# Additions behind the scores, the fourth product behind the expansions, and a recast first stage, in a four-layer graph network on one core

## The chip, the cores and the metric

The kernel runs on one core of one Trainium2 chip, in one launch. The metric is the device time of that launch in microseconds (us). Three executions of the kernel before gave 4064.07, 4064.95 and 4068.35 us; the median is 4064.95 us.

## The reference

Four graph layers act one after the other on the same graph: 3125 nodes with 256 features, 53125 edges sorted by destination, and in every layer a normalised, rectified copy `h` of `x` is worked on and the result is added to `x`.

```python
h = relu(layernorm(x)); x = x + segment_sum(w_e * (h @ W)[dst], src)         # layer 0
h = relu(layernorm(x)); x = x + sum_r blockmm(segment_sum(w_e * h[src], (r, dst)), W_r)
h = relu(layernorm(x)); x = x + transformer(h)      # scores Q[dst].K[src], softmax per dst, V[src]
h = relu(layernorm(x)); x = x + gat(h)              # scores s1[src]+s2[dst], leaky, softmax, Wh[src]
return x
```

Layers 2 and 3 are attention over the edges that arrive at a node: a score for each edge and each of 8 heads, a softmax over the edges of one destination, and a weighted sum of 256 values of the edge's source. In layer 2 a score is a dot product of 32 values per head, in layer 3 it is the sum of one value of the source and one of the destination.

## The kernel before, in words

`stages` (L1619) lists the parts of the program; each is closed by a barrier of all engines, so no work of one runs in the next. `constants_and_edges` loads the edges and builds the tables of edge tiles, `add_by_source` is layer 0, `collect`, `layer1_in` and `sum_relations` are layer 1, `layer2_in`, `attend` under the tag t2 and `transformer_rest` are layer 2, and `layer3_in`, `attend` under the tag t3 and `last_layer_out` are layer 3.

**The first stage.** SyncE (SP) issues ten loads: for each of `src`, `dst`, type, weight, and `dst` shifted by one edge (`nextn`), one load of 127 rows of 416 edges and one of the last, shorter row (L350 to L354). VectorE waits for all ten (L373), casts them and checks the order of the edges. In a second block SP loads the layer's weight and `x` (L424 to L426), VectorE takes the moments of `x` (`moments_on_vector`, L142 to L158), bins the edges (L517), counts them in 25 bins (L528), and turns the counts into places (L536 to L560) with small TensorE products into `p_col`. GpSimd then gathers blocks of edges (L392), TensorE transposes them, and VectorE makes the tables that every later stage reads (L565 to L615). Beside that, TensorE and ScalarE run layer 0's projection `h @ W` over 26 tiles, two at a time (L398 to L418 and L446 to L469); in TensorE's queue this loop stands ahead of the small products of `p_col`.

**`attend` (L1103).** Edges come in 112 groups of four tiles of 128 edges. A step `k` of the loop does several things on five engines, for different groups:

- GpSimd gathers the source rows of a group into one of 8 slots (L1204). A slot is free again when the four products of the group that held it are done.
- VectorE compares destinations for group k+1 (L1317, `oht`), scores group k (t2: L1411 and L1414; t3: one small addition, L1417), frees the index of that slot (L1412, L1418), weights the values of group k-5 by their softmax factors (L1427), and adds the four products of group k-6 to `acc` (L1377); it also does parts of the softmax of four groups together, in the steps with k % 4 equal to 0 (two scans, and the `chain` of ten small instructions, L1330 to L1355) and 1 (L1392 to L1399). In steps with k % 4 equal to 2 a rescaling of one tile of `acc` (L1369) comes ahead of the additions.
- TensorE makes the four products of group k-6 (L1243) into three banks `pM`, expands the destination's features for group k+1 by four products with `oht` (L1216, `pE`; 256 columns in t2, 8 in t3), and transposes the softmax's small tables (L1227 to L1262).
- ScalarE makes one-hot matrices for the products (L1300, L1304) and the exponentials; SP loads destinations and marks.

The order within a step is that in which each engine's `work` is written. On VectorE it is: comparison, the additions of k-6, softmax parts, score of k, `chain`, weighting of k-5. On TensorE: scores transposed, four products of k-6, expansions of k+1, the other softmax transposes. A product needs the weighting that VectorE issued one step earlier, an addition needs its product, and a product needs its bank to be emptied by the third addition before it.

Of the kernel before, what the change touches and what calls it, by code (L numbers as in the profile page):

```python
# [14 lines left out]
ACT = mybir.ActivationFunctionType  # L15
# [5 lines left out]
P = 128  # L21
N = 3125
D = 256
# [53 lines left out]
def build(nc, x, src, dst, edge_type_8, edge_weight, L0_gnn_weight, L1_gnn_weight, L2_gnn_Wq, L2_gnn_Wk,  # L77
# [18 lines left out]
    with top:  # L96
# [177 lines left out]
        def constants_and_edges():  # L274

            with ExitStack() as c:
# [19 lines left out]
                p_out = (p_own_s, p_own_d)  # L296
# [11 lines left out]
                w0 = sb(c, "w0", [P, 2, D])  # L308
                stats = sb(c, "stats0", [NP, NTP, 6])
                h = sb(c, "h0", [NP, 2, D])  # L310
                hT = sb(c, "hT0", [P, 2, 2, NP])
                s_w0, s_st, s_sq, s_mom, s_acc, s_zero = (
                    sem(c, "e_" + n) for n in "w0 st sq mom acc zero".split())
                h_made, turned, hT_made, made, taken = ([sem(c, f"e_{n}{s}") for s in range(2)]
                                                        for n in "h_made turned hT_made made taken".split())
# [5 lines left out]

                with nc.Block() as block:
# [40 lines left out]
                    def _(dve):  # L363
# [5 lines left out]
                        go(v.memset(typn[:, :], 0))  # L369
                        go(v.memset(one[:, :], 1.0))  # L370
                        v.memset(wgt[:, :], 0.0).then_inc(s_load, 1)
                        dve.wait_ge(s_load, 1)
                        dve.wait_ge(s_in, 16 * 10)  # L373
# [11 lines left out]
                with nc.Block() as block:  # L385
# [11 lines left out]
                    def _(act):  # L397
                        for s in range(2):  # L398
                            act.sem_inc(hT_made[s], 1)
                            act.sem_inc(taken[s], 1)  # L400
                        act.wait_ge(s_sq, 1)
                        nc.scalar.activation(rstd[:, :], rstd[:, :], ACT.Sqrt).then_inc(s_sq, 1)
                        act.wait_ge(s_mom, 1)

                        with act.Fori(0, NTP // 2) as it:
# [1244 lines left out]
```

## Time and profile before

The profiled execution took 4064.15 us, of which 4062.4 us are the span from its first to its last instruction.

| what | from the page |
|---|---|
| TensorE busy (products) | 2531.2 us, 62% |
| VectorE busy | 2313.0 us, 57% |
| GpSimd busy | 2096.3 us, 52% |
| ScalarE busy | 1020.6 us, 25% |
| TensorE's granted clock, mean | 0.724 |

A group of equal instructions has a line with its count, its busy time, the idle time of its engine just ahead of it, and what ended most of that. A granted clock of 1.00 is 2.4 GHz and 0.50 is 1.2 GHz; a stretch between has both. No engine is busy for the whole of the program, and stages have different limits, so a stage is read by itself.

### The profile page before, as it was taken

The page shows a single profiled execution, that of the slowest core. Times are in us where ns is not written, and L with a number is a line of the kernel's source. Part 1 is how long each engine was busy: PE and PEld are TensorE (multiplying, and loading weights), DVE is VectorE, ACT ScalarE, POOL GpSimd, SP SyncE. Part 2 cuts the span into 40 slices and gives each one's busy share as a digit, 9 for nine tenths or more (in the row PEclk, how much of TensorE's full clock was granted, in tenths as well). Part 3 has the DMA queues.
Part 4 walks back from the last instruction along what each step waited for, and adds up shares of the span by engine and source line. Part 5 has one row for each costly group of instructions (what it writes and reads, how often), then busy time and mean ns, then how long its engine had stood idle before and what let it go on. Part 6 is the DMA issues. An engine that isn't in the chain of part 4 may idle for free. (4 is left out here: it accounts for less than half of the span.)

```text
span 4062.4 us, 49442 instructions
## 1 busy us (share of the span) xinstructions
PE 2531.2 (62%) x8612; PEld 1804.2 (44%) x8613; DVE 2313.0 (57%) x5258; ACT 1020.6 (25%) x2645; POOL 2096.3 (52%) x1798
## 2 busy tenths in 40 slices
PE   1466666666095666647666666666573677777774
PEld 0344444444043444434444444444363465555553
DVE  2454444444334555553777777777635366666665
ACT  1232222222030000002222222222363332333231
POOL 0188888888206777742444444443000465565651
PEclk9776666666596776678888888888786765666666
DMA  2477777776653333324555555554000444444442
GB/s 98 137 107 102 102 102 103 102 101 86 152 242 118 105 105 105 104 73 156 170 159 161 162 161 162 160 163 127 21 0 8 135 124 114 121 119 119 117 116 59
DMA packets 258740, 475.10 MB, mean 117 GB/s; under 512 B 47708, under 2 KB 151430, under 8 KB 255366
## 3 DMA queue, kind: packets, MB, share of 16 engines
q0 software_dynamic: 142144, 298.04, 34.1%
q1 hardware_dynamic: 116550, 176.60, 13.3%
q14 instruction: 35, 0.29, 0.0%
q8 instruction: 11, 0.18, 0.0%
HBM read 360.15 MB, written 114.31 MB: 117 GB/s over the span
## 5 line engine op out<-in xcount | busy, mean ns | idle before, releaser
L1005 POOL DMA_INDIRECT partial<-msg,idx x440 | 712.9, 1620 | 178.1 <-DMA partial<-msg,idx 79.6
L1204 POOL DMA_INDIRECT t3rows<-wh_table,t3idx x448 | 490.1, 1094 | 556.1 <-DVE t3idx L1430 244.7
L1204 POOL DMA_INDIRECT t2rows<-kv_table,t2idx x448 | 451.2, 1007 | 570.0 <-PE t2pM L1243 264.5
L1058 POOL DMA_INDIRECT g1msg<-rel_table,g1idx x440 | 417.7, 949 | 322.0 <-DVE g1idx L1095 188.3
L1071 PE MATMUL g1pM<-g1msg,g1oh 128*128 128x256 f32 x880 | 338.8, 558 | 227.9 <-DMA g1msg<-rel_table,g1idx 166.0
L1243 PE MATMUL t3pM<-t3rows,t3oh 128*128 128x264 f32 x896 | 393.2, 613 | 118.1 <-DVE t3rows L1427 118.1
L968 PE MATMUL pE<-table,join 128*128 x880 | 380.4, 601 | 100.2 <-ACT join L981 97.2
L1243 PE MATMUL t2pM<-t2rows,t2oh 128*128 128x264 f32 x896 | 321.7, 519 | 166.0 <-DVE t2rows L1427 166.0
L1071 PEld LDWEIGHTS g1pM<-g1msg,g1oh 128*128 128x128 f32 x880 | 239.2, 282 | 327.9 <-DVE acc L1084 256.8
L1243 PEld LDWEIGHTS t3pM<-t3rows,t3oh 128*128 128x128 f32 x896 | 260.1, 304 | 199.2 <-issue 122.9
L1084 DVE TENSOR_TENSOR acc<-acc,g1pM 128x256 f32 x440 | 185.1, 421 | 247.6 <-PE g1pM L1071 188.9
L1377 DVE TENSOR_TENSOR acc<-acc,t3pM 128x264 f32 x448 | 192.3, 429 | 231.8 <-PE t3pM L1243 201.5
L1243 PEld LDWEIGHTS t2pM<-t2rows,t2oh 128*128 128x128 f32 x896 | 212.8, 254 | 240.8 <-issue 175.4
L968 PEld LDWEIGHTS pE<-table,join 128*128 128x128 f32 x880 | 216.5, 288 | 222.9 <-issue 203.6
L1377 DVE TENSOR_TENSOR acc<-acc,t2pM 128x264 f32 x448 | 192.3, 429 | 193.3 <-PE t2pM L1243 149.8
L961 PE MATMUL pJ<-same,ohw 128*128 128x128 f32 x880 | 173.5, 358 | 175.3 <-DVE ohw L934 174.3
L1216 PE MATMUL t2pE<-table,t2oht 128*128 x896 | 254.6, 434 | 25.0 <-DVE t2oht L1317 15.8
L961 PEld LDWEIGHTS pJ<-same,ohw 128*128 128x128 f32 x880 | 147.2, 253 | 242.2 <-DVE ohw L934 238.0
L945 DVE TENSOR_TENSOR idx<-where,spare 128x4 int32<-128x4 f32 x110 | 18.0, 164 | 415.9 <-DMA partial<-msg,idx 415.7
L987 ACT ACTIVATE msg<-pE 128x256 f32<-128x256 f32 x440 | 168.6, 383 | 291.6 <-PE pE L968 284.2
L1216 PEld LDWEIGHTS t2pE<-table,t2oht 128*128 128x128 f32 x896 | 196.1, 225 | 86.4 <-issue 51.2
L1216 PEld LDWEIGHTS t3pE<-table,t3oht 128*128 128x128 f32 x896 | 176.4, 275 | 36.9 <-issue 20.5
(334 smaller groups left out, 3940.6 us busy)
## 6 DMA issues: line engine op xcount, KB each, us to landing
t2bl<-ldst_seq SPq DMA_DIRECT2D x112, 256.0 KB, 5.4
t3bl<-ldst_seq SPq DMA_DIRECT2D x112, 256.0 KB, 4.0
bs<-src_seq SPq DMA_DIRECT2D x110, 256.0 KB, 3.9
rel_table<-ry SPq DMA_DIRECT2D x26, 1024.0 KB, 3.8
partial<-acc SPq DMA_DIRECT2D x4, 3328.0 KB
part<-partial SPq DMA_DIRECT2D x4, 3200.0 KB, 22.7
t2rows<-kv_table,t2idx POOLq DMA_INDIRECT x448, 3.7
t3rows<-wh_table,t3idx POOLq DMA_INDIRECT x448, 2.8
```

The lines of the kernel that those rows point to most:

```text
L945: v.tensor_tensor(idx[:, q % R0, :], where[:, :], spare[:, :], ALU.add).then_inc(idx_made, 1)
L961: ins = nc.tensor.matmul(pJ[q % 2][:, i * P:(i + 1) * P], ohw[:, q % 2, i, :], same[:, q % 2, i, :], start=True, stop=True)
L968: nc.tensor.matmul(pE[n % 2][:, 0:D], join[:, q % 2, i * P:(i + 1) * P], table[:, bass.ds(own[i], 1), :], start=True, stop=True).then_inc( ...
L987: nc.scalar.activation(msg[:, q % R0, i, :], pE[n % 2][:, 0:D], ACT.Copy).then_inc(messaged, 1)
L1005: nc.gpsimd.indirect_dma_start(partial, bass.IndirectOffsetOnAxis(ap=idx[:, q % R0, i:i + 1], axis=0), msg[:, q % R0, i, :], None, compute ...
L1058: nc.gpsimd.indirect_dma_start(msg[:, q, i, :], None, rel_table, bass.IndirectOffsetOnAxis(ap=idx[:, q, i:i + 1], axis=0)).then_inc(filled ...
L1071: nc.tensor.matmul(product(q, i), oh[:, q * G + i, :], msg[:, q, i, :], start=True, stop=True).then_inc(summed, 1)
L1084: v.tensor_tensor(at, at, product(q, i).unsqueeze(1), ALU.add).then_inc(added, 1)
L1204: nc.gpsimd.indirect_dma_start(rows[:, k, i, :], None, table_of, bass.IndirectOffsetOnAxis(ap=idx[:, k, i:i + 1], axis=0)).then_inc(gather ...
L1216: ins = nc.tensor.matmul(pE[k % 2][:, i * front:(i + 1) * front], oht[:, k % 2, i * P:(i + 1) * P], table[:, bass.ds(own[i], 1), 0:front], ...
L1243: nc.tensor.matmul(product(g, i), oh[:, g % 4, i, :], rows[:, g, i, front:wide], start=True, stop=True).then_inc(summed, 1)
L1377: v.tensor_tensor(a, a, product(k - LAG, i).unsqueeze(1), ALU.add).then_inc(added, 1)
```

## The change

There are three parts.

1. In `attend`, VectorE's block of rescaling and four additions moves from right behind the comparison to behind the score (and ahead of `chain` and the weighting). On TensorE the first three products stay where they were, the softmax transposes follow, then the expansions, and the fourth product comes last. Both t2 and t3 use this function.
2. The five edge arrays are loaded in three pieces: 112 rows, 15 rows and the last row; `nextn` goes through ScalarE's queue. The weight and `x` of layer 0 are loaded right behind them instead of in the second block.
3. Layer 0's projection leaves `constants_and_edges`. A new first stage `begin` runs `constants_and_edges` and then the general `project` (L655) that later layers use. The moments are taken behind `block_of`, while the blocks are gathered. The stores of the tables go through ScalarE's queue, and the wait for the zeroed `partial` (`s_zero`) gets a block of its own behind the projection.

The first fence is the order of VectorE in a plain step of t3 before: `t3oht` is the comparison, `own_d` the tile numbers, `t3pM` the products' banks, `t3sc` the score, `t3idx` the freed index, and the last row is the weighting.

```order
L1317 TENSOR_SCALAR t3oht<-t3bl,iota_p 128x512
...
L882 TENSOR_LOAD own_d
...
L1377 TENSOR_TENSOR acc<-acc,t3pM1 128x264
...
L1377 TENSOR_TENSOR acc<-acc,t3pM2 128x264
...
L1377 TENSOR_TENSOR acc<-acc,t3pM0 128x264
...
L1377 TENSOR_TENSOR acc<-acc,t3pM1 128x264
...
L1417 TENSOR_TENSOR t3sc<-t3rows,t3pE1 128x4x8
...
L1418 COPY t3idx<-src_idx 128x4
...
L1427 TENSOR_TENSOR t3rows<-t3rows,t3pcols 128x4x264
```

And the same step in the changed kernel:

```order
L1300 TENSOR_SCALAR t3oht<-t3bl,iota_p 128x512
...
L1384 TENSOR_TENSOR t3sc<-t3rows,t3pE1 128x4x8
...
L1385 COPY t3idx<-src_idx 128x4
...
L859 TENSOR_LOAD own_d
...
L1401 TENSOR_TENSOR acc<-acc,t3pM1 128x264
...
L1401 TENSOR_TENSOR acc<-acc,t3pM2 128x264
...
L1401 TENSOR_TENSOR acc<-acc,t3pM0 128x264
...
L1401 TENSOR_TENSOR acc<-acc,t3pM1 128x264
...
L1410 TENSOR_TENSOR t3rows<-t3rows,t3pcols 128x4x264
```

The score and the index have moved ahead of the four additions; nothing is added or dropped.

On TensorE, the row of a step of t3 with k % 4 equal to 0, before (`t3pE` is the expansion, one of four alike, and `t3top_of` the transposed ends of the scans):

```order
L1243 MATMUL t3pM2<-t3rows,t3oh 128x264
...
L1243 MATMUL t3pM0<-t3rows,t3oh 128x264
...
L1243 MATMUL t3pM1<-t3rows,t3oh 128x264
...
L1243 MATMUL t3pM2<-t3rows,t3oh 128x264
...
L882 TENSOR_LOAD own_d
...
L1216 MATMUL t3pE1<-table,t3oht 128x8
...
L1250 MATMUL t3pB<-ident,t3top_of 1x128 x2
```

And in the changed kernel:

```order
L1221 MATMUL t3pM2<-t3rows,t3oh 128x264
...
L1221 MATMUL t3pM0<-t3rows,t3oh 128x264
...
L1221 MATMUL t3pM1<-t3rows,t3oh 128x264
L1229 MATMUL t3pB<-ident,t3top_of 1x128 x2
...
L859 TENSOR_LOAD own_d
...
L1193 MATMUL t3pE1<-table,t3oht 128x8
...
L1221 MATMUL t3pM2<-t3rows,t3oh 128x264
```

The fourth product now has the transposes and the four expansions ahead of it.

The loads, in the first block:

```diff
                     def _(sp):
-                        last = (P - 1) * EC
                         sp.wait_ge(s_load, 1)
-                        for a, to in ((src, srcn), (dst, dstn), (edge_type_8, typn), (edge_weight, wgt)):
-                            sp.dma_start(to[0:P - 1, :], a[0:last].rearrange("(p e) -> p e", e=EC)).then_inc(s_in, 16)
+                        for a, to in ((dst, dstn), (src, srcn), (edge_type_8, typn), (edge_weight, wgt)):
+                            sp.dma_start(to[0:even, :], a[0:even * EC].rearrange("(p e) -> p e", e=EC)).then_inc(s_in, 16)
+                            sp.dma_start(to[even:P - 1, :], a[even * EC:last].rearrange("(p e) -> p e", e=EC)).then_inc(s_in, 16)
                             sp.dma_start(to[P - 1:P, 0:E - last], a[last:E].rearrange("(p e) -> p e", p=1)).then_inc(s_in, 16)
 
-                        sp.dma_start(nextn[0:P - 1, :], dst[1:last + 1].rearrange("(p e) -> p e", e=EC)).then_inc(s_in, 16)
-                        sp.dma_start(nextn[P - 1:P, 0:E - last - 1], dst[last + 1:E].rearrange("(p e) -> p e", p=1)).then_inc(s_in, 16)
+                        sp.wait_ge(s_set, 1)
+                        sp.dma_start(w0[:, :, :], L0_gnn_weight.rearrange("(k p) n -> p k n", p=P)).then_inc(s_w0, 16)
+                        sp.dma_start(X[:, 0:NF, :], x[0:NF * NP, :].rearrange("(t p) f -> p t f", p=NP)).then_inc(s_x, 16)
+                        sp.dma_start(X[0:LAST, NF, :], x[NF * NP:N, :]).then_inc(s_x, 16)
+
+                    @block.scalar
+                    def _(act):
+                        act.wait_ge(s_load, 1)
+                        act.dma_start(nextn[0:even, :], dst[1:even * EC + 1].rearrange("(p e) -> p e", e=EC)).then_inc(s_in, 16)
+                        act.dma_start(nextn[even:P - 1, :], dst[even * EC + 1:last + 1].rearrange("(p e) -> p e", e=EC)).then_inc(s_in, 16)
+                        act.dma_start(nextn[P - 1:P, 0:E - last - 1], dst[last + 1:E].rearrange("(p e) -> p e", p=1)).then_inc(s_in, 16)
 
                     @block.tensor
```

The moments behind `block_of`, and the new first stage:

```diff
                         v.tensor_scalar(block_of[:, :], block_f[:, :], float(EC - 1), None, ALU.min).then_inc(s_off, 1)
+                        dve.wait_ge(s_x, 32)
+                        moments_on_vector(dve, X, stats, s_st, s_sq, go)
                         go(v.tensor_copy(own_d[:, :], p_own_d[0:1, 0:ET]))
                         go(v.tensor_copy(own_rep[:, :], p_own_d[:, 0:ET]))
                         for i in range(4):
```

```diff
+        def begin():
+
+            with ExitStack() as c:
+                w0 = sb(c, "w0", [P, 2, D])
+                s_w0, s_zero = sem(c, "w0_in"), sem(c, "zero_in")
+                constants_and_edges(w0, s_w0, s_zero)
+                with nc.Block() as block:
+                    @block.tensor
+                    def _(pe):
+                        pe.wait_ge(s_w0, 16)
+
+                def put(who, eng, it, s, pO, made, taken, stored):
+                    if who == "act":
+                        eng.wait_ge(made[s], it + 2)
+                        nc.scalar.activation(table[:, bass.ds(it * 2 + s, 1), :].rearrange("p t f -> p (t f)"),
+                                             pO[s][0:NP, 0:D], ACT.Copy).then_inc(taken[s], 1)
+                project("d0", whole(w0), D, 1, put, copies=1)
+                with nc.Block() as block:
+                    @block.sync
+                    def _(sp):
+                        sp.wait_ge(s_zero, 16 * G0)
 
         def whole(wt):
```

TensorE's step:

```diff
+                                def add_up(i):
+
                                     n = (k - LAG) * GA + i
                                     need(pe, added, NA * GA, it, n - (1 if g == 0 and i < 2 else 2))
                                     nc.tensor.matmul(product(g, i), oh[:, g % 4, i, :], rows[:, g, i, front:wide],
                                                      start=True, stop=True).then_inc(summed, 1)
-                            if exists(it, k + 1):
-                                expand(it, k + 1)
+
+                                for i in range(GA - 1):
+                                    add_up(i)
                             if c4 == 0 and softmax_of_last:
                                 pe.wait_ge(ends_made, it * 2 + (s + 1))
                                 for j in range(2):
...
+                            if exists(it, k - LAG):
+                                add_up(GA - 1)
 
                         pe.wait_ge(blank, 5)
```

VectorE's step (the block is moved unchanged):

```diff
                                 compare(it, k + 1)
-                            if exists(it, k - LAG):
-                                own = owners(dve, own_d, it, k - LAG, NT, GA, NA * GA)
...
-                                for i in range(GA):
-                                    n = (k - LAG) * GA + i
-                                    dve.wait_ge(summed, it * (NA * GA) + (n + 1))
-                                    need(dve, added, NA * GA, it, n)
-                                    a = acc[:, bass.ds(own[i], 1), :]
-                                    v.tensor_tensor(a, a, product(k - LAG, i).unsqueeze(1), ALU.add).then_inc(added, 1)
                             if c4 == 0 and exists(it, k - 4):
...
+                                own = owners(dve, own_d, it, k - LAG, NT, GA, NA * GA)
+                                if (k - LAG) % 4 == 0:
+                                    r = (k - LAG) // 4
...
+                                    dve.wait_ge(summed, it * (NA * GA) + (n + 1))
+                                    need(dve, added, NA * GA, it, n)
+                                    a = acc[:, bass.ds(own[i], 1), :]
+                                    v.tensor_tensor(a, a, product(k - LAG, i).unsqueeze(1), ALU.add).then_inc(added, 1)
                             if c4 == 0 and exists(it, k - 4):
                                 dve.wait_ge(ends_turned, it * 2 + (s + 1))
                                 chain(it, s)
```

## Rows read from the trace of the kernel before

**Rows 1.** Busy time per engine in the two attention loops, granted clock, share of DMA.

```profile
core 0: us, PE busy (x) PEld busy (x) DVE busy (x) ACT busy (x) POOL busy (x), PEclk, DMA share, GB/s
1896.00:2885.00 989.00, 624.18 (x2128) 449.47 (x2128) 760.61 (x1461) 269.03 (x767) 451.09 (x448) 0.82 0.55 157
3187.00:4036.00 849.00, 605.59 (x2128) 486.14 (x2128) 523.95 (x1372) 263.53 (x755) 489.19 (x447) 0.60 0.42 114
```

**Rows 2.** The weightings of both loops by line: count, ns, first and last start.

```profile
L1427 DVE TENSOR_TENSOR t2rows<-t2rows,t2pcols x112: 1239/1249/1259, 1935.8 to 2874.2; 128x1056 f32<-128x1056 f32 x112
L1427 DVE TENSOR_TENSOR t3rows<-t3rows,t3pcols x112: 1237/1251/1301, 3220.2 to 4029.1; 128x1056 f32<-128x1056 f32 x112
```

**Rows 3.** Timeline of the edge loads: start, duration, engine, line, idle before.

```profile
7.32 8.38 SPq L351 DMA_DIRECT2D dstn<-in_dst  x1
...
49.56 0.38 DVE L374 CAST srcf<-srcn 128x416 f32<-128x416 int32 x1 [45.38 <-DMA nextn<-in_dst]
```

**Rows 4.** Timeline of the first stage: VectorE, and the next stage's first load.

```profile
70.82 8.72 DVE L145 BATCH_NORM_STATS2 stats<-X 128x6 f32<-128x256 f32 x26 [14.07 <-DMA X<-in_x]
...
81.91 0.38 DVE L517 TENSOR_SCALAR bind<-dstf 128x416 f32<-128x416 f32 x1
...
139.17 0.15 DVE L536 COPY cols<-p_col 25x1 f32<-25x1 f32 x1 [26.38 <-PE p_col L471]
...
155.09 1.77 DVE L565 COPY meta<-p_meta 128x448 f32<-128x448 f32 x2 [7.58 <-PE p_meta L488]
...
184.15 2.77 SPq L912 DMA_DIRECT2D bs<-src_seq  x5
```

**Rows 5.** Transposes of the fourth layer's projection, by line.

```profile
L703 PE MATMUL d3pT<-ident,d3h x52: 272/273/477, 3140.0 to 3177.9; 128*128 128x128 f32 x52
```

**Rows 6.** Timeline of t3: weightings, products, additions and expansions.

```profile
3661.45 1.26 DVE L1427 TENSOR_TENSOR t3rows<-t3rows,t3pcols 128x1056 f32<-128x1056 f32 x1 [1.96 <-ACT t3pcols L1291]
...
3662.84 3.88 PE L1243 MATMUL t3pM<-t3rows,t3oh 128*128 128x264 f32 x8 [1.81 <-DVE t3rows L1427]
...
3666.51 1.71 PE L1216 MATMUL t3pE<-table,t3oht 128*128 x8
3666.87 0.43 DVE L1377 TENSOR_TENSOR acc<-acc,t3pM 128x264 f32 x1 [0.45 <-PE t3pM L1243]
...
3667.38 1.25 DVE L1427 TENSOR_TENSOR t3rows<-t3rows,t3pcols 128x1056 f32<-128x1056 f32 x1
...
3672.38 0.95 PE L1216 MATMUL t3pE<-table,t3oht 128*128 x8
...
3673.21 1.25 DVE L1427 TENSOR_TENSOR t3rows<-t3rows,t3pcols 128x1056 f32<-128x1056 f32 x1
...
3677.53 0.43 DVE L1377 TENSOR_TENSOR acc<-acc,t3pM 128x264 f32 x1 [0.38 <-PE t3pM L1243]
...
3679.84 0.28 DVE L1330 COPY t3behind<-t3pB 1x128 f32<-1x128 f32 x1 [0.52 <-PE t3pB L1250]
...
3691.40 1.26 DVE L1427 TENSOR_TENSOR t3rows<-t3rows,t3pcols 128x1056 f32<-128x1056 f32 x1 [1.89 <-ACT t3pcols L1291]
```

**Rows 7.** Timeline of t2: weightings, products, first addition, expansions, score.

```profile
2388.55 1.25 DVE L1427 TENSOR_TENSOR t2rows<-t2rows,t2pcols 128x1056 f32<-128x1056 f32 x1
...
2389.93 2.05 PE L1243 MATMUL t2pM<-t2rows,t2oh 128*128 128x264 f32 x8 [2.65 <-DVE t2rows L1427]
2390.78 0.43 DVE L1377 TENSOR_TENSOR acc<-acc,t2pM 128x264 f32 x1 [0.59 <-PE t2pM L1243]
...
2392.14 1.99 PE L1216 MATMUL t2pE<-table,t2oht 128*128 x8 [0.16 <-issue]
...
2393.05 1.22 DVE L1411 TENSOR_TENSOR t2prod<-t2rows,t2pE 128x1024 f32<-128x1024 f32 x1
...
2395.43 1.25 DVE L1427 TENSOR_TENSOR t2rows<-t2rows,t2pcols 128x1056 f32<-128x1056 f32 x1
```

**Rows 8.** The score product of t2 by line: waits for gathered rows (us, times).

```profile
  DMA t2rows<-kv_table,t2idx: 5.3, 5
```

More of the change, by code:

```diff
@@ L307, in constants_and_edges @@
                 s_planes, s_line, s_flat = (sem(c, "e_" + n) for n in ("planes", "line", "flat"))
-                w0 = sb(c, "w0", [P, 2, D])
                 stats = sb(c, "stats0", [NP, NTP, 6])
[L310 to L315, printed above, removed]
+                s_st, s_sq = (sem(c, "e_" + n) for n in "st sq".split())
                 srcn, dstn, typn, nextn = (sb(c, n, [P, EC], I32) for n in ("srcn", "dstn", "typn", "nextn"))
@@ L320, in constants_and_edges @@
                             "set in const ch pe cnt end rows seq x blk off ready tr trc fill m mc".split())
+                even = 112
+                last = (P - 1) * EC
                 with nc.Block() as block:
@@ L369, in _ @@
                         go(v.memset(typn[:, :], 0))
+                        v.memset(wgt[:, :], 0.0).then_inc(s_load, 1)
                         go(v.memset(one[:, :], 1.0))
-                        v.memset(wgt[:, :], 0.0).then_inc(s_load, 1)
+                        v.memset(X[:, NF:NTP, :], 0.0).then_inc(s_set, 1)
                         dve.wait_ge(s_load, 1)
-                        dve.wait_ge(s_in, 16 * 10)
+                        dve.wait_ge(s_in, 16 * 15)
                         go(v.tensor_copy(srcf[:, :], srcn[:, :]))
@@ new lines, in _ @@
+                        for k, seq in ((1, ldst_seq), (2, src_seq)):
+                            act.wait_ge(s_trc, k + 1)
+                            for i in range(4):
+                                act.dma_start(seq[i * q * P:(i + 1) * q * P].rearrange("(p e) -> p e", e=P),
+                                             seqt[:, k, i, :]).then_inc(s_seq, 16)
+                        act.wait_ge(s_planes, 1)
+                        for i in range(4):
+                            act.dma_start(planes[i * q:(i + 1) * q, :], plane[:, i, :]).then_inc(s_seq, 16)
@@ L1418, in work @@
                                     v.tensor_copy(idx[:, slot, :], src_idx[:, tiles(it, k + NA)]).then_inc(idx_made, 1)
+                            if exists(it, k - LAG):
+                                own = owners(dve, own_d, it, k - LAG, NT, GA, NA * GA)
+                                if (k - LAG) % 4 == 0:
+                                    r = (k - LAG) // 4
+                                    dve.wait_ge(factors_spread, it * 2 + (r + 1))
+                                    need(dve, added, NA * GA, it, (k - LAG) * GA)
+                                    a = acc[:, bass.ds(own[0], 1), :].rearrange("p t (h d) -> p (t h) d", h=H)
+                                    v.tensor_tensor(a, a, pB[:, 2 * P:2 * P + H].unsqueeze(2).to_broadcast([NP, H, HB]),
+                                                    ALU.mult).then_inc(rescaled, 1)
+                                    dve.wait_ge(rescaled, it * 2 + (r + 1))
+                                for i in range(GA):
+                                    n = (k - LAG) * GA + i
+                                    dve.wait_ge(summed, it * (NA * GA) + (n + 1))
+                                    need(dve, added, NA * GA, it, n)
+                                    a = acc[:, bass.ds(own[i], 1), :]
+                                    v.tensor_tensor(a, a, product(k - LAG, i).unsqueeze(1), ALU.add).then_inc(added, 1)
                             if c4 == 0 and exists(it, k - 4):
@@ L1617, in _ @@
                         sp.wait_ge(s_o, 16 * (len(cuts) + 1))
-        stages = [constants_and_edges,
+        stages = [begin,
                   add_by_source,
```

74 lines of the change are left out of this document (4 added, 70 removed).

## The prediction

> **What bounds the kernel now.** I read the busy time of the stages first, then the waits of the lines that pace the attention loops, then single steps on the timeline. No engine is full in either loop: in t2 the busiest, VectorE, works 761 of 989 us, in t3 TensorE 606 of 849 [rows 1]. So what counts is the chain from one weighting to the next. There are 112 weightings in each loop; t2's lie (2874.2 - 1935.8)/111 = 8.45 us apart on average, t3's (4029.1 - 3220.2)/111 = 7.29 [rows 2]. The granted clock is 0.82 in t2 and 0.60 in t3 [rows 1]: t3 runs mostly at the lower level of 1.2 GHz.
>
> In a plain step of t3 the chain is: weighting at 3661.45, products from 3662.84 for 3.88 us, the fourth addition at 3666.87 behind a wait for its product, next weighting at 3667.38 [rows 6]. The expansions (1.71 us, from 3666.51) run beside the last addition, the score and the next weighting: they cost nothing, but they leave little of TensorE's time free. In t2 VectorE carries the score as well, 2.38 us from 2393.05 to the weighting at 2395.43; the only idle time in the step is 0.59 us ahead of the first addition, and the expansions (1.99 us) lie under the additions and the score [rows 7].
>
> The first stage is a chain of waits. VectorE waits 45.38 us for the edge loads, 14.07 for `x`, 26.38 for a small product that stands behind the projection in TensorE's queue, and 7.58 for the gathered blocks [rows 3, 4]; the next stage's first load is issued at 184.15 [rows 4].
>
> **The change part by part: the first stage.** SP's issue of the short second piece of `dst` took 8.38 us, because it stands behind a 127-row load of 0.2 MB [rows 3]; five such pairs fill the 45.38 us. The Trainium skill ("DMA: Bandwidth & Descriptors", section on why a DMA increments its semaphore by 16) says that the number of engines of a load is the largest up to 16 that divides its outer dimension: one for 127 rows, 16 for 112, 15 for 15. By that rule the loads would be spread and short, and the 8.38 us row agrees with the first half of it.
>
> No row shows a 112-row load of this array. The bounds are an end as late as now, 49.56, and an end no sooner than the memsets plus some 15 issues. A load of 3 MB of `x` arrived within 14.07 us of wait [rows 4], so 1 MB of edges is worth about 5 us when spread; with issues from about 4 us on I take casts at 11 us, a gain of 38.5.
>
> From the cast to the binning at 81.91 lie 32.35 us, of which 14.07 (wait for `x`) and 70.82 to 81.91 = 11.09 (moments) leave this place: 7.2 remain, and the binning comes at 18.2. From it to the end of the counts are 139.17 - 26.38 - 81.91 = 30.88 us; the wait of 26.38 goes with the projection; places follow to 155.09 - 7.58 = 147.51, 8.34 us. That gives 57.4. Then the moments, 11.09, run while the blocks are gathered, which hides the 7.58: 68.5. From 155.09 to 184.15 are 29.06 us of tables and the stage's end. `x` is issued behind the edges and has over 30 us to arrive. So far 97.6.
>
> The projection is now in nobody's shadow. The fourth layer's, of the same 26 tiles, spans 3140.0 to 3177.9 from its first to its last transposes [rows 5]; with the first tile's rectification and the last outputs I take 41. Two more blocks begin and end; the 7.2 above hold such a change of blocks beside the casts and the check of the order, so each costs less than that: I take 1.5 for both, bounds 0 and 7. Sum 140: the stage ends 44 us sooner. Bounds: 34 to 48, if the zeroing of `partial` still writes while the blocks are gathered, or the loads land a little sooner.
>
> **The attention of t3.** In the plain low step the score and the index leave the path, 3667.38 - 3666.87 = 0.51 less the addition's own 0.43: -0.1; the expansions enter it, since the fourth product now stands behind them: +1.71. The step goes from 5.93 to about 7.5, +1.6. VectorE has little to hide them with: a comparison and one small addition are all that stands ahead of the additions. In the next step (5.83) the clock has risen by the time of the expansions, which take 0.95 [rows 6]: +0.85, or +1.6 where it stays low; I take +1.2. With k % 4 = 0, scans and score between the fourth addition (3677.53) and `chain` (3679.84) [rows 6], 2.31 us less 0.43, move ahead of the additions and under the products, against up to 1.71 of expansions and the transposes: 0, bounds -1.0 and +1.7. With k % 4 = 1 the weighting waited 1.89 us for the factors from ScalarE [rows 6]; their products now precede the expansions, so this wait goes and 1.71 of expansions and the products of the softmax come ahead of the fourth addition in its place: +0.2, bounds -0.9 and +1.7. Sum 3.0 per four steps, 28 times: **+84 us**. Bounds: at the upper clock level throughout, +0.85 in two steps and about -0.95 in each of the others, 28 x -0.2 = -6; at the lower, +1.6 twice and +0.2, 28 x 3.4 = +95.
>
> **The attention of t2.** Here the score covers the expansions. After the weighting the first product starts 1.38 us later (2388.55, 2389.93); three quarters of 2.05, the 1.99 of expansions and the last quarter end at 5.4 after the weighting [rows 7]. VectorE, freed of its 0.59 of waiting, needs the fourth product at 6.88 - 0.59 - 0.43 = 5.86: it is there in time. So such a step gains up to 0.59, I take 0.55, and so does the one with k % 4 = 0, where scans lie under the products too. With k % 4 = 2 the rescaling fills that wait already: 0. With k % 4 = 1 softmax products join TensorE's part of the path and I count nothing: 0, bounds -0.6 and +1. Sum -1.1, 28 times: **-31 us**, bounds -66 (0.59 in all four) and +28, where plain steps run at the lower level and TensorE, with products of 3.88 and expansions 1.8 times as long (1.71 to 0.95 in t3), is late by a microsecond in half of them.
>
> **The sum.** 4064.15 - 44 + 84 - 31 = 4073 for the profiled execution, whose span of 4062.4 us lies 1.75 inside it; the median of the runs is 0.8 higher: **4074 us**, 0.2% slower.
>
> **The rivals.** *The expansions cost little in t3.* This holds if TensorE is granted the upper level in t3 because its work now comes in one piece per step. For it: the expansions took 0.95 there, and t2 has 0.82. Against it: t3's clock is 0.60 with TensorE busier than in t2 [rows 1], and TensorE would idle longer at a step's end, from the fourth product to the next step's first. Price: t3 between -6 and half of +84, say +20, t2 -31 to -66: 4064 - 44 + 20 - 45 = 3995. It decides from the point at which t3's clock passes about 0.8. This is the case on the other side, faster.
>
> *The split loads gain nothing.* The Trainium skill (same page, "Rules for kernel authors") advises against two transfers to disjoint partition parts, since both use the same engines; by this rule the loads would not get shorter. As a mechanism here: 1 MB arrives at the rate of the present loads, 0.2 MB in about 8.4 us, and the casts stay near 45. Against it speaks `x`, 3 MB in 14 us on the same queue [rows 4]. The first stage gains some 8 instead of 44: 4110.
>
> *Gathers become the wait in t2.* A slot is freed by the fourth product, now behind the expansions, up to 1.7 us later, and a score that starts 2393.05 - 2388.55 = 4.50 us after a weighting can start up to 3.2 earlier, behind the weighting's own 1.25 [rows 7]. Only 5.3 us in 5 of 112 scores are lost to gathers now [rows 8]; that leaves some margin. If it is used up and one group in four waits 1 to 2 us, t2 loses 28 to 56: 4102 to 4130. It decides where the fourth product of a group ends less than a gather's time ahead of the score two steps later.
>
> **How the numbers follow.** Forecast 0.52, first rival 0.26, second 0.07, third 0.15. The forecast's own range is 4030 to 4115 and its centre is near the bound of 0.2% (8 us) below which a measurement of this kernel cannot be told from no change: of its 0.52, 0.26 is slower, 0.14 within, 0.12 faster. The first rival is faster in 0.24 of 0.26, the other two are slower. Faster 0.36, within 0.16, slower 0.48. The range from 4010 to 4122 leaves out half of the first rival and the ends of the others.
>
> **What would show it.** Right: casts near 11 us and the first load of layer 0's scatters near 140; in t3 VectorE's wait ahead of the fourth addition grows by about 1.7 in low steps while those ahead of the first three shrink; t3's weightings lie 0.7 further apart (near 8.0), t2's 0.28 closer (near 8.2). The first rival would show as a clock above 0.8 in t3, the second as casts at 45, the third as waits of the t2 score on gathered rows in 28 or more places. Wrong would also be a fourth addition of t2 that waits for its product by more than half a microsecond in plain steps.

## The result, and the profile after

The changed kernel takes 4138.04 us (4136.67 to 4141.03) against 4064.51 for the kernel before in the same session: a ratio of 1.0183, 95% interval 1.0166 to 1.0201. It is slower, as forecast, but by 74 us and not by 9, and it lies above the range that ended at 4122. The profiled execution has a span of 4135.5 us.

The two loops and their weightings, to be read beside [rows 1, 2] (busy time by stretch, then the line of the weightings with first and last start):

```profile
core 0: us, PE busy (x) PEld busy (x) DVE busy (x) ACT busy (x) POOL busy (x), PEclk, DMA share, GB/s
1857.00:2846.00 989.00, 628.03 (x2128) 449.60 (x2128) 761.04 (x1472) 276.72 (x783) 470.18 (x448) 0.82 0.57 158
3140.00:4110.00 970.00, 682.11 (x2128) 513.24 (x2128) 519.95 (x1374) 263.59 (x755) 514.41 (x447) 0.54 0.39 100
```

```profile
L1410 DVE TENSOR_TENSOR t2rows<-t2rows,t2pcols x112: 1237/1251/1257, 1896.5 to 2827.1; 128x1056 f32<-128x1056 f32 x112
L1410 DVE TENSOR_TENSOR t3rows<-t3rows,t3pcols x112: 1239/1251/1259, 3173.2 to 4103.1; 128x1056 f32<-128x1056 f32 x112
```

From [rows 2] and these, with t2's and t3's first and last weighting as marks: t2 begins 1935.8 - 1896.5 = 39.3 us sooner; t2's loop is 930.6 us, 7.9 shorter; t3's is 929.9, 121.0 longer (808.9 before). -39.3 - 7.9 + 121.0 = +73.8, the whole difference. The granted clock of t3 fell from 0.60 to 0.54; t2's is the same.

The first stage on the timeline (start, duration, engine, line, idle before and its end; answers [rows 3, 4]):

```profile
4.12 0.47 SPq L345 DMA_DIRECT2D dstn<-in_dst  x1
...
10.19 0.38 DVE L379 CAST srcf<-srcn 128x416 f32<-128x416 int32 x1 [5.47 <-DMA wgt<-in_edge_weight]
...
17.99 0.38 DVE L470 TENSOR_SCALAR bind<-dstf 128x416 f32<-128x416 f32 x1 [4.43 <-PEq L117]
...
51.50 0.14 DVE L489 COPY cols<-p_col 25x1 f32<-25x1 f32 x1 [0.55 <-PE p_col L430]
...
58.82 8.58 DVE L145 BATCH_NORM_STATS2 stats<-X 128x6 f32<-128x256 f32 x26
...
70.97 1.76 DVE L520 COPY meta<-p_meta 128x448 f32<-128x448 f32 x2
...
141.44 3.06 SPq L889 DMA_DIRECT2D bs<-src_seq  x5
```

The first load of 15 rows (L345) is issued in 0.47 us, the casts start at 10.19 (forecast 11), the binning at 17.99 (18.2), the first places at 51.50, the moments run from 58.82 beside the gather, the tables begin at 70.97 with no wait in front (68.5), and the scatters' first load is issued at 141.44 (140): 42.7 us sooner. The stages between that load and t2 lose 3.4 of it again, so that t2 begins 39.3 sooner.

A plain stretch of t3 (the weighting at 3614.89 opens a step with k % 4 = 2; answers [rows 6]):

```profile
3614.89 1.25 DVE L1410 TENSOR_TENSOR t3rows<-t3rows,t3pcols 128x1056 f32<-128x1056 f32 x1
...
3616.27 3.00 PE L1221 MATMUL t3pM<-t3rows,t3oh 128*128 128x264 f32 x6 [1.87 <-DVE t3rows L1410]
...
3619.07 1.71 PE L1193 MATMUL t3pE<-table,t3oht 128*128 x8
...
3622.00 0.43 DVE L1401 TENSOR_TENSOR acc<-acc,t3pM 128x264 f32 x1 [2.16 <-PE t3pM L1221]
3622.35 1.25 DVE L1410 TENSOR_TENSOR t3rows<-t3rows,t3pcols 128x1056 f32<-128x1056 f32 x1
...
3623.73 3.00 PE L1221 MATMUL t3pM<-t3rows,t3oh 128*128 128x264 f32 x6 [1.88 <-DVE t3rows L1410]
...
3626.53 1.72 PE L1193 MATMUL t3pE<-table,t3oht 128*128 x8
...
3629.82 1.25 DVE L1410 TENSOR_TENSOR t3rows<-t3rows,t3pcols 128x1056 f32<-128x1056 f32 x1
```

The fourth addition waits 2.16 us for a product that stands behind 1.71 us of expansions; the steps take 7.46 and 7.47 us. Over the loop the additions of t3 have 405.8 us of idle time in front of them, 349.9 of it for products (the page's group; before it was 231.8 and 201.5):

```profile
L1401 DVE TENSOR_TENSOR acc<-acc,t3pM 128x264 f32 x448 | 192.1, 429 | 405.8 <-PE t3pM L1221 349.9
```

TensorE itself pauses for longer. In the four steps of the kernel before, apart from the pause behind `chain`, only one opened with a pause this long, 1.81 us [rows 6]; the step after it opened with 0.54 (first row below). Over the loop the products have 173.8 us of idle time in front of them instead of 118.1:

```profile
3668.76 3.79 PE L1243 MATMUL t3pM<-t3rows,t3oh 128*128 128x264 f32 x8 [0.54 <-DVE t3rows L1427]
```

```profile
L1243 PE MATMUL t3pM<-t3rows,t3oh 128*128 128x264 f32 x896 | 393.2, 613 | 118.1 <-DVE t3rows L1427 118.1
```

```profile
L1221 PE MATMUL t3pM<-t3rows,t3oh 128*128 128x264 f32 x896 | 457.2, 665 | 173.8 <-DVE t3rows L1410 173.8
```

And t2, one run of four steps from k % 4 = 0 on:

```profile
2352.11 1.25 DVE L1410 TENSOR_TENSOR t2rows<-t2rows,t2pcols 128x1056 f32<-128x1056 f32 x1
...
2361.81 1.24 DVE L1410 TENSOR_TENSOR t2rows<-t2rows,t2pcols 128x1056 f32<-128x1056 f32 x1
...
2367.76 3.62 PE L1193 MATMUL t2pE<-table,t2oht 128*128 x8
...
2372.40 0.43 DVE L1401 TENSOR_TENSOR acc<-acc,t2pM 128x264 f32 x1 [3.98 <-PE t2pM L1221]
...
2372.75 1.25 DVE L1410 TENSOR_TENSOR t2rows<-t2rows,t2pcols 128x1056 f32<-128x1056 f32 x1
...
2379.42 1.25 DVE L1410 TENSOR_TENSOR t2rows<-t2rows,t2pcols 128x1056 f32<-128x1056 f32 x1
...
2381.80 1.22 DVE L1378 TENSOR_TENSOR t2prod<-t2rows,t2pE 128x1024 f32<-128x1024 f32 x1 [0.73 <-DMA t2rows<-kv_table,t2idx]
...
2386.58 1.25 DVE L1410 TENSOR_TENSOR t2rows<-t2rows,t2pcols 128x1056 f32<-128x1056 f32 x1
```

Beside these, the rest of the weightings of before (t2 with k % 4 = 1, 2 and 3, and t3's with k % 4 = 1):

```profile
2405.89 1.24 DVE L1427 TENSOR_TENSOR t2rows<-t2rows,t2pcols 128x1056 f32<-128x1056 f32 x1
...
2415.12 1.26 DVE L1427 TENSOR_TENSOR t2rows<-t2rows,t2pcols 128x1056 f32<-128x1056 f32 x1
...
2423.03 1.25 DVE L1427 TENSOR_TENSOR t2rows<-t2rows,t2pcols 128x1056 f32<-128x1056 f32 x1
...
3682.52 1.24 DVE L1427 TENSOR_TENSOR t3rows<-t3rows,t3pcols 128x1056 f32<-128x1056 f32 x1
```

With [rows 6, 7] the steps with k % 4 = 0, 1, 2, 3 were 10.46, 9.23, 7.91, 6.88 us in t2 and are 9.70, 10.94, 6.67, 7.16. In t3 they were 9.31, 8.88, 5.93, 5.83 and are 9.76, 9.23, 7.46, 7.47 in the stretches read. Single stretches can mislead, so here are the averages over each loop, from the starts of all 112 weightings:

| mean step, us | k % 4 = 0 | 1 | 2 | 3 |
|---|---|---|---|---|
| t2 before | 10.23 | 9.11 | 7.62 | 6.88 |
| t2 after | 9.51 | 10.34 | 6.83 | 6.93 |
| t3 before | 9.51 | 8.42 | 5.85 | 5.42 |
| t3 after | 9.72 | 9.17 | 7.36 | 7.29 |

In t2's step with k % 4 = 1 shown above the fourth addition waits 3.98 us: the expansions take 3.62 there. In the last of the four steps the score waits 0.73 us for gathered rows. Over t2 there are 26 such waits:

```profile
  DMA t2rows<-kv_table,t2idx: 17.5, 26
```

### The profile page after: what moved, and what is told of

Its sections match the earlier page's. It is cut to its first block and busy times, and to the rows that moved or that the text cites. A ratio compares the mean times of both kernels' runs of the same rounds, so it can differ in the third digit from the quotient of the medians.

```text
span 4135.5 us, 49521 instructions
## 1 busy us (share of the span) xinstructions
PE 2610.3 (63%) x8612; PEld 1832.7 (44%) x8613; DVE 2313.2 (56%) x5284; ACT 1010.4 (24%) x2619; POOL 2143.1 (52%) x1798
## 5 line engine op out<-in xcount | busy, mean ns | idle before, releaser
L1181 POOL DMA_INDIRECT t3rows<-wh_table,t3idx x448 | 515.4, 1150 | 655.3 <-DVE t3idx L1413 245.1
L1181 POOL DMA_INDIRECT t2rows<-kv_table,t2idx x448 | 470.2, 1050 | 548.5 <-issue 234.9
L1221 PE MATMUL t3pM<-t3rows,t3oh 128*128 128x264 f32 x896 | 457.2, 665 | 173.8 <-DVE t3rows L1410 173.8
L1401 DVE TENSOR_TENSOR acc<-acc,t3pM 128x264 f32 x448 | 192.1, 429 | 405.8 <-PE t3pM L1221 349.9
L1221 PEld LDWEIGHTS t2pM<-t2rows,t2oh 128*128 128x128 f32 x896 | 190.8, 230 | 311.1 <-issue 230.1
L1193 PE MATMUL t2pE<-table,t2oht 128*128 x896 | 274.1, 461 | 20.6 <-DVE t2oht L1300 15.6
L1193 PEld LDWEIGHTS t2pE<-table,t2oht 128*128 128x128 f32 x896 | 207.5, 238 | 66.6 <-issue 30.6
L1193 PEld LDWEIGHTS t3pE<-table,t3oht 128*128 128x128 f32 x896 | 204.6, 323 | 31.8 <-issue 18.5
```

The lines of the kernel that those rows point to most:

```text
L1181: nc.gpsimd.indirect_dma_start(rows[:, k, i, :], None, table_of, bass.IndirectOffsetOnAxis(ap=idx[:, k, i:i + 1], axis=0)).then_inc(gather ...
L1193: ins = nc.tensor.matmul(pE[k % 2][:, i * front:(i + 1) * front], oht[:, k % 2, i * P:(i + 1) * P], table[:, bass.ds(own[i], 1), 0:front], ...
L1221: nc.tensor.matmul(product(g, i), oh[:, g % 4, i, :], rows[:, g, i, front:wide], start=True, stop=True).then_inc(summed, 1)
L1401: v.tensor_tensor(a, a, product(k - LAG, i).unsqueeze(1), ALU.add).then_inc(added, 1)
```

## The experiments

Theory 1: t3 loses because the fourth product stands behind the expansions. Theory 2: this opens a pause in TensorE's work, the clock falls with it, and the lower clock is a part of the loss. The rival to both: VectorE's order, or what the first stage leaves behind, is the cause. Below, "loop" is the time from the first to the last weighting. e4, e5, e8, e9 and e12 are one execution each; the other times are medians of four.

**One part alone.** `e1_first_stage` is the changed kernel with the old `attend`; `e2_attention` is the kernel before with the new `attend`; `e3_t2_new_t3_old` calls the new function for t2 and the old one for t3:

```diff
-layer2_in, lambda: attend("t2", kv_table, D, floor=0.0, scale=SCALE), transformer_rest,
-layer3_in, lambda: attend("t3", wh_table, H, slope=0.2), last_layer_out]
+layer2_in, lambda: attend_new("t2", kv_table, D, floor=0.0, scale=SCALE), transformer_rest,
+layer3_in, lambda: attend_old("t3", wh_table, H, slope=0.2), last_layer_out]
```

> The changed loads and first stage with the attention loops in their old order. The traces have the first load of the scatters at 141.44 instead of 184.15 and the first weighting of t2 39.3 us earlier. Theory 1 (the first stage gains about 40 us by itself, all of the loss is in attention): 4064.5 - 40 = 4024 us, between 4018 and 4030. Rival (the later stages pay for the earlier start, as scatters that last 2.8 us longer hint): less than 30 gained, above 4035.

Measured: 4021.54 us, ratio 0.9897 (0.9881 to 0.9914); 4064.5 x 0.9897 = 4022.6, so the first stage is worth 42 us by the ratio.

> The changed attention alone, with the old loads and first stage. Theory 1: t2 8 us shorter, t3 121 us longer from first to last weighting, so 4064.5 + 113 = 4178 us, between 4170 and 4186. Rival (attention is slower only because the first stage changed what runs beside it): below 4120.

Measured: 4179.35 us, ratio 1.0277 (1.0260 to 1.0294): 113 us lost, with the old first stage. The two parts add up: -42 + 113 = 71 against 74.

> The changed first stage, t2 in the new order, t3 in the old one. Theory 1: t3 back at 809 us between its first and last weighting, t2 at 931, in all 4138 - 121 = 4017 us, between 4010 and 4024. Rival (t3's low clock is inherited from what stands before it, not from its own order): t3 stays above 880, total above 4085.

Measured: 4014.91 us, ratio 0.9876 (0.9859 to 0.9892). With t3 in its old order its loop is 805 us and its clock 0.61 again (row below). The loss sits in t3's own order.

**One engine's order alone.** In `e4_vector_order_alone` TensorE keeps the old order, in `e5_tensor_order_alone` VectorE does:

```diff
 # e4, TensorE
-for i in range(GA - 1): add_up(i)
+for i in range(GA): add_up(i)
+if exists(it, k + 1): expand(it, k + 1)
 ...
-if exists(it, k + 1): expand(it, k + 1)
-if exists(it, k - LAG): add_up(GA - 1)
 # e5: additions back behind compare(it, k + 1); on TensorE three products,
 # expansions, fourth product, then the softmax transposes
```

> The changed first stage and VectorE's new order, with TensorE's old order (four products, expansions, softmax transposes) in both loops. Theory 1 (t3's loss is the fourth product's place behind the expansions and nothing else; VectorE's order alone gains there): t3's plain low steps 5.8 us instead of 7.46, its loop 740 to 770 us from first to last weighting against 807 in the old order. In t2 the fourth product needs the first addition, which now comes behind the score, and the expansions need the fourth product, so the next score may wait for them: t2 0 to 90 us longer than 931. Total 3960 to 4070 us. Rival (VectorE's order is what costs in t3): t3 above 880, total above 4100.

Measured: 4137.43 us. Missed: t2's loop is 1023 us, just beyond what was expected, and t3's is 833, between theory 1's 770 and the rival's 880, and 28 longer than in the old order of e3. The total lies above 4100, where the rival put it, mostly because of t2. t3's plain steps are no longer than expected (5.76 and 4.52 us in the stretch from 3603.00 to 3613.28); the step with k % 4 = 0 is, 10.92 us on average against 9.58 in e3. In the steps with k % 4 = 0 and 1 the softmax's small products stand behind four products and the expansions. The waits of VectorE in t3 (us in total, times, longest) show the weighting waiting for the factors, `chain` for the transposed ends of the scans, and the score, now ahead of the additions, for gathers:

```profile
DVE t3rows L1408 <- ACT t3pcols L1272: 82.5, 28, 3.1
...
DVE t3behind L1311 <- PE t3pB L1231: 32.3, 26, 1.4
...
DVE t3sc L1382 <- DMA t3rows<-wh_table,t3idx: 30.0, 26, 1.3
```

So the plain steps agree with theory 1. The softmax's steps suggest that the change's other move, the small products ahead of the expansions, is needed with VectorE's new order; e6 below differs from e4 in t3 by this move alone and shows it, 748 us against 833.

> The changed first stage, VectorE's old order, and on TensorE three products, expansions, fourth product, then the softmax transposes. Theory 1: the expansions stand ahead of the fourth addition in every step and no score covers them: about +1.5 us in each of 112 steps of t3 (807 + 170 = 977 us between the weightings) and +1.4 or more in t2 (931 + 160 = 1090 or more), total 4021.5 + 330 = 4350 us. Rival (the expansions hide under the additions): both loops within 20 us of the old order, total below 4060.

Measured: 4446.91 us, t2's loop 1204 us and t3's 964. Where the additions stand ahead of the score, the expansions are on the path in both loops, as theory 1 says. TensorE's order here is not quite that of the changed kernel, since the softmax transposes come last, so this run does not price the changed order by itself.

**The expansions' price.** `e8_t3_expand_twice` issues each expansion of t3 twice.

```diff
-                                ins = nc.tensor.matmul(pE[k % 2][:, ...
+                                for _ in range(1 if dots else 2):
+                                    ins = nc.tensor.matmul(pE[k % 2][:, ...
```

> The changed kernel with each of the four expansions of t3 issued twice into the same place (448 products more, same output). Theory 1 (in t3 the expansions stand on the path, at the lower clock level in nearly every step): 112 x 1.55 to 1.71 = 174 to 192 us more, 4312 to 4330 us. Rival A (the loss is the order of VectorE, the expansions are covered): below 4180. Rival B (a longer stretch of products raises the clock, so a doubled expansion costs half): about +95, 4233 us.

Measured: 4224.39 us, 86 more, half of theory 1's figure and near rival B's. The typical step with k % 4 = 1 costs 1.71 us more (10.94 against 9.23), as theory 1 says; but the clock of the loop rose (0.60 against 0.54), and the mean step with k % 4 = 2 grew by 0.5 us only (7.36 to 7.83). More work on the path cost half of its price: this is what put theory 2 forward.

**The clock.** `e9_t3_filled_pause` fills the pause behind the fourth product in t3:

```diff
+                                if not dots:
+                                    for _ in range(2):
+                                        nc.tensor.matmul(pE[0][:, 512:768], ident[:, :], X[:, 0, 0:D],
+                                                         start=True, stop=True)
```

> The changed kernel, and in t3 two products of constant tiles (their result is never read) behind the fourth product of each step, where TensorE otherwise waits about 2 us for the next weighting. Theory 2 (beside the place of the fourth product, the lower clock that came with the new pause in t3 is a part of the loss: 0.50 in plain steps against 0.55 to 0.65 before): the clock rises in the plain steps, these fall from 7.46 to 5.5 to 6.5 us, total 60 to 110 us less, 4030 to 4080. Theory 1 alone (the place of the product is all): the clock stays, the filling lies in the pause, total 4138 within 10, or more where the filling outlasts the pause.

Measured: 3999.68 us, 138 less than the changed kernel (130 of it in t3's loop), with 448 products more in the trace's count. This rules out theory 1 alone. `e12_t3_old_filled` puts the same two products at the end of each step of the old order:

> As e3 (t3 in the old order), with the same two filling products per step in t3 as e9, behind TensorE's last work of the step. It sets the two orders of t3 side by side with the same filling. If the place of the fourth product costs little once the clock is up, t3 lies within 30 us of e9's 800 us between the weightings if the clock rises here too. If the old order leaves no pause for them at the lower level (products 3.88 and expansions 1.71 of 5.93 us), the filling lengthens plain steps to about 7 us and t3 to 850 or more, total 4060 or more.

Measured: 3974.95 us. The stretch of t3's loop in e3 (old order), e8, e9 (new, filled) and e12 (old, filled); the eleventh column is the granted clock:

```profile
3171.00:3977.00 806.00, 582.32 (x2053) 466.04 (x2052) 511.42 (x1333) 259.59 (x745) 459.12 (x421) 0.61 0.42 113
```

```profile
3169.00:4190.00 1021.00, 754.42 (x2910) 600.21 (x2910) 505.74 (x1332) 259.55 (x745) 489.73 (x422) 0.60 0.34 89
```

```profile
3165.00:3966.00 801.00, 595.49 (x2505) 454.68 (x2504) 512.83 (x1333) 259.58 (x745) 479.70 (x422) 0.82 0.44 114
```

```profile
3172.00:3941.00 769.00, 595.86 (x2498) 456.31 (x2497) 511.67 (x1333) 259.60 (x745) 444.21 (x421) 0.78 0.44 118
```

and the weightings of e9 and e12:

```profile
L1413 DVE TENSOR_TENSOR t3rows<-t3rows,t3pcols x112: 1239/1251/1296, 3165.6 to 3965.5; 128x1056 f32<-128x1056 f32 x112
```

```profile
L1743 DVE TENSOR_TENSOR t3rows<-t3rows,t3pcols x112: 1237/1253/1308, 3172.8 to 3940.8; 128x1056 f32<-128x1056 f32 x112
```

Without filling the old order takes 805 us at 0.61 and the new one 930 at 0.54: 125 apart. With it they take 768 at 0.78 and 800 at 0.82: 32 apart. So the new order costs little once the clock is up. The pairs do not say what the fall from 0.61 to 0.54 cost by itself, because the expansions that the order puts on the path are themselves longer at the lower level (1.71 us against 0.95). As an estimate, a straight line between the new order's two points (930 at 0.54, 800 at 0.82) puts it at about 898 at the old order's 0.61: some 93 of the 125 would be the order at the old clock and some 32 the fall. A plain step of e9 in which the expansions run at the upper level:

```profile
3601.77 1.25 DVE L1413 TENSOR_TENSOR t3rows<-t3rows,t3pcols 128x1056 f32<-128x1056 f32 x1
...
3604.59 0.95 PE L1193 MATMUL t3pE<-table,t3oht 128*128 x8
...
3606.24 0.43 DVE L1404 TENSOR_TENSOR acc<-acc,t3pM 128x264 f32 x1 [0.57 <-PE t3pM L1221]
3606.58 1.25 DVE L1413 TENSOR_TENSOR t3rows<-t3rows,t3pcols 128x1056 f32<-128x1056 f32 x1
```

The expansions are still ahead of the fourth product, but take 0.95 us, the fourth addition waits 0.57, and the step takes 4.81 us instead of 7.46. The score of t3 now loses 68.7 us to gathers in 33 places, where the changed kernel lost 16.2 in 6; whether these are the remaining 32 us was not tried.

**Better orders.** `e6_t3_four_products_first` makes in t3 all four products, then the softmax's, then the expansions; `e7_and_t2_step_1` also moves the fourth product ahead of the expansions in t2's steps with k % 4 = 1:

```diff
-                                for i in range(GA - 1):
+                                for i in range(GA - 1 if dots else GA):
                                     add_up(i)
 ...
+                            late = dots and exists(it, k - LAG)
+                            if late and c4 == 1: add_up(GA - 1)
                             if exists(it, k + 1): expand(it, k + 1)
-                            if exists(it, k - LAG): add_up(GA - 1)
+                            if late and c4 != 1: add_up(GA - 1)
```

> As changed, but in t3 TensorE makes all four products, then the softmax transposes, then the expansions; t2 stays in the new order. Theory 1: t3's plain low steps 5.8 us, steps with k % 4 = 0 about 8.7 (scans and score under the products), with k % 4 = 1 7.5 to 8.5, sum 27 to 28 per four steps against 29.3 in the old order and 34.0 in the changed kernel: 28 x 1.3 to 2.3 = 36 to 64 us less than e3, total 4015 - 50 = 3965 us. Rival (the clock falls further when VectorE's waits change, and takes the gain): t3 at or above 29.3 per four steps, total at or above 4015.

Measured: 3958.51 us, ratio 0.9727 (0.9711 to 0.9743). Theory 1's number held, and the clock did not fall further. t3's loop is 748 us at a clock of 0.62: from the changed kernel it differs in the place of the fourth product in t3 alone, and its loop is 182 us shorter.

> As e6, and in t2's steps with k % 4 = 1 the fourth product goes ahead of the expansions (behind the softmax's small products). The changed kernel's trace has 3.98 us of waiting for that product in such a step, of 10.94. Theory 1: the wait goes, and the next score waits instead for expansions that end later; of the 4 us I expect 1 to 2.5 to stay, 28 to 70 us less than e6, 3895 to 3937 us. Rival (the low clock of that step only moves the wait to the next step): within 10 us of e6.

Measured: 3876.16 us, ratio 0.9521 (0.9505 to 0.9537), a gain larger than expected. The step with k % 4 = 1 takes 7.25 us on average instead of 9.97 in e6. In the one shown (2232.11 to 2239.29) the fourth product comes at 2237.50 and the expansions behind it take 1.99 where they took 3.62:

```profile
2232.11 1.24 DVE L1413 TENSOR_TENSOR t2rows<-t2rows,t2pcols 128x1056 f32<-128x1056 f32 x1
...
2237.50 0.71 PE L1221 MATMUL t2pM<-t2rows,t2oh 128*128 128x264 f32 x2
...
2238.38 1.99 PE L1193 MATMUL t2pE<-table,t2oht 128*128 x8 [0.17 <-issue]
...
2239.29 1.25 DVE L1413 TENSOR_TENSOR t2rows<-t2rows,t2pcols 128x1056 f32<-128x1056 f32 x1
...
2240.85 1.22 DVE L1381 TENSOR_TENSOR t2prod<-t2rows,t2pE 128x1024 f32<-128x1024 f32 x1
```

The expansions are at the length that they have at the upper level [rows 7], and the next score (2240.85) does not wait for them.

`e10_filled_chain` adds six filling products to e7 behind TensorE's work in the steps of both loops with k % 4 = 0, `e11_one_more_fill` one more in t3's other steps.

> As e7, and in steps with k % 4 = 0 of both loops six products of constant tiles (result never read) behind TensorE's last work of the step, where it waits some 4 us for VectorE's chain. Theory 2: the clock stays up in the steps with k % 4 = 1 and 2, t3's 7.3 and 5.5 us fall by 1 to 2 and 0.5 to 1, t2's 7.3 in the step with k % 4 = 3 by up to 0.7; 28 x 2 to 3.5 = 56 to 98 us less than e7, 3780 to 3820. Rival (the filling delays the next products, or the clock does not follow): at or above 3876.

Measured: 3853.62 us, ratio 0.9478 (0.9462 to 0.9493): 18 us better than e7 by the ratios, less than expected, although t3's clock rose from 0.61 to 0.75. In t3 only the step with k % 4 = 1 became clearly shorter, 6.67 us on average against 7.26.

> As e10, and in t3's other three kinds of step one product of constant tiles (result never read) behind the expansions. Theory 2 (t3's clock follows how little TensorE pauses): clock above 0.80 in t3 instead of 0.75, plain steps nearer to 4.5 than to 5.5 us, 28 x 1 to 2 = 28 to 56 us less than e10, 3800 to 3825. Rival (at the lower level TensorE has no pause there, so the product only delays the next ones by up to 0.9 us in three of four steps): up to 75 us more, 3854 to 3930.

Measured: 3851.67 us, ratio 0.9477 (0.9461 to 0.9493), no different from e10, with t3's clock at 0.85. Neither the gain nor the rival's loss came. t3 waits 33.5 us for gathered rows (22 places), but e7 did so too (30.3 us, 22 places), so gathers are not shown to be what took the gain; what did stays open. e10 and e11 are the fastest versions found, 5.2% below the kernel before.

## Why the prediction was wrong

**The first stage: right.** -44 forecast, -42.7 at the first load of the scatters, -42 alone in e1. Loads, moments, places and the projection each came within 3 us of their place in the sum. The forecast that a 112-row and a 15-row load are short held with the durations above; the Trainium skill's rule of the number of engines ("DMA: Bandwidth & Descriptors", section on why a DMA increments its semaphore by 16) agrees, and the rival drawn from its advice against split transfers ("Rules for kernel authors") does not apply where the split takes a load off a single engine: casts at 10.19. In the traces these loads move about 25 GB/s before, and up to 359 once they are split.

**t3: the term that failed, +84 against +121.** The mechanism was as described, and the plain low step (7.5 forecast, 7.46 measured) was exact. The step that failed is the clock in the other steps: for the step with k % 4 = 3 the working took 0.95 us of expansions from a stretch in which the clock had risen, and so +1.2; here they take 1.72 and the step is 7.47, +1.6 against the step in [rows 6]. On average over the loop the four steps together grew by (929.9 - 808.9)/111 x 4 = 4.4 us where 3.0 was the sum: +0.2, +0.8, +1.5 and +1.9 for k % 4 = 0, 1, 2, 3, against 0, +0.2, +1.6 and +1.2. The stretch of before that the sums were taken from had mostly the lower level; over the loop, steps with k % 4 = 3 had lasted from 4.8 to 5.9 us and 11 of 27 steps with k % 4 = 1 under 7.9, and of both kinds nearly all are now at one length, 7.47 and 9.23. This share of the upper level was lost with the change, from 0.60 down to 0.54. The upper bound of +95 was also too low by the prediction's own terms: it took 0 and +0.2 for the steps with k % 4 = 0 and 1, whose bounds were +1.7 each. With these it would have been 28 x 6.6 = +185, and +121 would have lain inside.

**The first rival named the clock, with the sign the wrong way round.** It let the clock rise because TensorE's work comes in one piece. It fell. The prediction held a longer pause from the fourth product to the next step's first against this rival, and such a pause is there (1.87 and 1.88 us in plain steps); with it filled (e9) the clock is 0.82. That the new pause is what lowered the clock is argued from this and not shown by itself, since the same filling raised the clock in the old order too (0.61 to 0.78, e12). The Trainium skill ("TensorE: Matmul & The Clock Gate", Part 1) says that the chip gates TensorE's clock by how busy it has been; the three pairs of 0.54 and 0.60 (e8), 0.54 and 0.82 (e9), 0.61 and 0.78 (e12) agree with that direction. Over whole loops the share of busy time does not order the clocks, though: before, TensorE worked 606 of 849 us in t3 at 0.60 and 624 of 989 in t2 at 0.82 [rows 1].

**t2: -31 against -8.** Two terms were off. The step with k % 4 = 1 was counted as 0 with bounds -0.6 and +1.0; it grew by 1.2 on average (1.7 in the stretch read), because the clock is low in it after the pause of `chain` (4.0 us without a product; granted clock 0.50 while the expansions run), the expansions take 3.62 and the fourth product is behind them (e7 takes this away and gains 73 us in t2's loop, 858.5 against 931.8 in e6). And the plain step with k % 4 = 3, where 0.55 was to be gained, stayed as it was (6.88 and 6.93): gathers came in place of the wait for products, 0.73 in the stretch read, 17.5 us in 26 places over the loop. This is the third rival, in the place that it named, at about a third of its price. The steps with k % 4 = 0 (-0.7 on average) and 2 (-0.8, where nothing was counted) were better than forecast, so that -8 is a sum of errors that partly cancel.

## What to carry to other kernels

Before a matrix product is moved behind another one, look for what covers the second on the engine that waits: the same move that the long score of t2 covers is bare in t3, and a part shared by two loops should be costed in each of them, and in each kind of step. Where an engine has two clock levels, a bound from one stretch is no bound, because a new pause can go with a lower clock in every step, as in t3; cost the loop once at each level, carry each step's own bounds into the sum, and ask which pauses the change opens. The best version here keeps the change's first stage and VectorE's order, and puts the fourth product back ahead of the expansions in t3 and in t2's steps with k % 4 = 1.

## What the runs showed of the hardware

Products whose result nobody reads made a kernel 138 us faster: two per step in t3's pause lifted the granted clock of that loop from 0.54 to 0.82 and shortened a plain step from 7.46 to 4.81 us. The same filling gained 37 us in t3's old order, at 0.61 and 0.78, and six filling products behind `chain` some 18 in the best order. One more in t3's other steps lifted the clock from 0.75 to 0.85 and gained nothing, so a higher clock is not yet a shorter loop.
